# Weights multiplied into the gathered rows of four steps at a time, in the edge stage of a graph attention layer

**Profile.** One profiled execution on the slowest core, in us unless ns is written; L12 is line 12 of the kernel. 1 busy time (PEld: TensorE's weight loads), 2 busy tenths in 40 slices (PEclk: granted clock), 3 DMA queues, 4 the chain that ended last, 5 costly groups with the idle time before them and its releaser, 6 DMA issues. The chain is left out here.

```text
span 1596.4 us, 30343 instructions
## 1 busy us (share of the span) xinstructions
PE 1403.2 (88%) x7286; PEld 968.9 (61%) x7287; DVE 1125.9 (71%) x2052; ACT 870.1 (55%) x2145; POOL 785.1 (49%) x787
## 2 busy tenths in 40 slices
PE   6979999999999999968999999976888899888871
PEld 2446777676776767743566688854555555555551
DVE  5359999999999999874344422224777778787767
ACT  1367777777777777740222122236666666666522
POOL 1146666666666666730000100017777777777723
PEclk9989999999999999988999999986999999999986
DMA  4347676767666676757000034433333333333551
GB/s 151 106 138 194 192 194 192 191 197 186 201 189 198 190 198 187 183 148 262 1 1 1 0 137 138 155 129 106 105 105 102 105 105 100 103 104 104 98 47 64
DMA packets 156730, 211.76 MB, mean 133 GB/s; under 512 B 65476, under 2 KB 116872, under 8 KB 156168
## 3 DMA queue, kind: packets, MB, share of 16 engines
q0 software_dynamic: 45056, 139.90, 32.5%
q1 hardware_dynamic: 108216, 64.97, 14.1%
q10 hardware_dynamic: 3408, 6.29, 1.1%
HBM read 181.66 MB, written 29.43 MB: 132 GB/s over the span
## 5 line engine op out<-in xcount | busy, mean ns | idle before, releaser
L640 POOL DMA_INDIRECT G<-A_table,ixr x352 | 391.9, 1113 | 202.1 <-DVE hb L682 95.5
L1228 POOL DMA_INDIRECT G<-L_table,tab_ix x352 | 350.0, 994 | 262.4 <-SPq L1219 153.9
L1495 PE MATMUL pw<-G,ohf 128*128 128x264 f32 x704 | 232.0, 427 | 34.0 <-DVE G L1261 33.7
L778 PE MATMUL pz<-w1e,ep 128*128 128x512 f32 x704 | 234.4, 414 | 8.6 <-DVE G L674 7.5
L674 DVE TENSOR_TENSOR G<-pz,G 128x1024 f32<-128x1024 f32 x176 | 214.9, 1221 | 29.7 <-PE pz L780 14.2
L780 PE MATMUL pz<-B,ohT 128*128 x704 | 219.2, 393 | 0.0
L792 PE MATMUL pp<-hb,oh 128*128 128x512 f32 x616 | 175.0, 406 | 32.7 <-DVE hb L682 32.7
L682 DVE SCALAR_TENSOR_TENSOR hb<-G,hb 128x1024 fp32r<-128x1024 f32 x154 | 188.0, 1221 | 2.0
L1495 PEld LDWEIGHTS pw<-G,ohf 128*128 128x128 f32 x704 | 116.3, 196 | 91.1 <-DVE G L1261 44.2
L737 ACT ACTIVATE hb<-G 128x1024 fp32r<-128x1024 f32 x154 | 161.1, 1046 | 3.4 <-DVE G L674 3.4
L792 PEld LDWEIGHTS pp<-hb,oh 128*128 128x128 f32 x616 | 110.6, 189 | 82.1 <-DVE hb L682 41.1
(11 more groups left out here) (215 smaller groups left out, 2152.2 us busy)
## 6 DMA issues: line engine op xcount, KB each, us to landing
ef<-in_efT SPq DMA_DIRECT2D x178, 128.0 KB, 3.3
L_table<-row SPq DMA_DIRECT2D x20, 1056.0 KB, 4.6
G<-A_table,ixr POOLq DMA_INDIRECT x352, 4.0
G<-L_table,tab_ix POOLq DMA_INDIRECT x352, 2.8
A_table<-Ab ACTq DMA_DIRECT2D x20, 256.0 KB, 2.0
meta_b<-in_meta SPq DMA_DIRECT2D x184, 4.0 KB
xTs<-in_xT SPq DMA_DIRECT2D x1, 2560.0 KB, 10.4
xs<-in_x SPq DMA_DIRECT2D x1, 2560.0 KB, 19.3
```

Source lines behind the costliest of these rows:

```text
L640: pool.indirect_dma_start(G[:, j % GR, :], None, A_dram, bass.IndirectOffsetOnAxis(ap=ixr[:, j:j + 1], axis=0)).then_inc(g_in[j % GR], 16)
L778: mm(z, ep[:, j // CE % 2, j % CE * P:(j % CE + 1) * P], m.w1e[:, w, :], start=(w == 0), stop=False)
L1228: pool.indirect_dma_start(G[:, n % 2, j, :], None, T_dram, bass.IndirectOffsetOnAxis(ap=m.tab_ix[:, t:t + 1], axis=0)).then_inc(g_in[n % 2 ...
L1495: last = mm(pw[:, j // 2 % 2, 0:ROW], ohf[:, 1 - b, j, :], G[:, 1 - b, j, :], start=(j % 2 == 0), stop=(j % 2 == 1))
```

**Timings so far.**

- time before, median of 3 runs: 1598.55 us (1596.52 to 1600.09)
- profiled execution, its own time: 1598.16 us
- its span in the trace: 1596.4 us
- TensorE matmul busy: 1403.2 us (88%)
- VectorE busy: 1125.9 us (71%), 2052 instructions
- ScalarE busy: 870.1 us (55%)
- GpSimd busy: 785.1 us (49%)
- granted TensorE clock, mean: 0.964 of full speed

**Reference program.**

```python
h_all = jnp.einsum('nf,rof->rno', x, W).reshape(r, n, h, d)
h_src = h_all[edge_type, src]
h_dst = h_all[edge_type, dst]
scores = jnp.einsum('ehd,hd->eh', h_src, attn_src) + jnp.einsum('ehd,hd->eh', h_dst, attn_dst)
scores = jnp.where(scores > 0, scores, NEG_SLOPE * scores)
amax = jnp.maximum(jax.ops.segment_max(scores, dst, num_segments=n), 0.0)
w = jnp.exp(scores - amax[dst])
denom = jax.ops.segment_sum(w, dst, num_segments=n) + 1e-12
w = w / denom[dst]
msg = h_src * w[..., None]
out = jax.ops.segment_sum(msg, dst, num_segments=n)
```

**Change tried.** CH is the number of steps that one multiply covers. `messages(k)` of VectorE multiplies CH steps of 32 x 8 values, so 128x512 before and 128x1024 after. Where j % CH == CH - 1, VectorE issues the multiply of the next CH steps: before at j = 1, 3, 5, ... 13, after at j = 3, 7 and 11, and in both at j = 0 for the first. TensorE waits for a multiply at every CH-th step.

```diff
             FILL = {0: 6, 4: 2, 6: 2, 10: 1, 12: 4, 14: 2}
-            CH = 2
+            CH = 4
             SCO = 5
```

**Outcome.** The edit cost 1.5% of the run time.

The kernel after takes 1621.26 us (median; 1616.71 to 1625.12) against 1598.03 us before: a ratio of 1.0153, with a 95% interval of 1.0137 to 1.0169. It is 23 us slower, where 1601.8 us and at most 1606 us were forecast.

A forecast was written before the change was run, and what follows sets the result against it. The second edge stage's chain and gather stream were taken to run at nearly one pace. Of 8 us chain growth, waits absorb most; 2 to 3 us slip and 1 us at the end make plus 3 us: 1601.8 us, range 1598 to 1606.

The forecast's parts named there:

- VectorE's saved work is worth little: Second edge stage: halving the multiplies saves 13.6 us of VectorE work over 22 groups, little of it reaching the end.
- At the group's start TensorE, and the multiply by the mask with it, come 0.53 us later: Group's start: TensorE waits 0.53 us more for the longer multiply, and the second multiply by the mask moves with it.
- The scores come out 0.1 us earlier, because the multiply ahead of them is gone: Each group's scores: about 0.1 us earlier despite the later start, since no multiply stands ahead of them any more.
- The step maxima come 0.53 us later: Step maxima of a group: the multiply ahead of them stays and is longer, so they start 0.53 us later.
- The chain grows by 0.4 us a group: Hand-offs between engines in a group of 16 steps: net about 0.4 us longer, 8 us in 20 groups.
- Waits for gathers absorb most of it, and the gathers slip by 2 to 3 us: Early groups' waits take some 3 us of growth, the last scores' 5.36 us wait more; gathers slip 2 to 3 us.
- The way to the other side, 1593 us: Rival: chain gains 0.62 us of saved work a group, last gathers land earlier; faster by over 0.2% given 0.11.

**Why the prediction was wrong.**

**The main cause.** One long multiply for four steps, in place of two, makes a group's chain of hand-offs between the engines about 1.5 us longer: at three hand-offs what stands behind a multiply comes about 0.5 us later, and the multiply that left the place ahead of the scores gave nothing back there. With three of 16 gathers left out, so that gathers set nothing, the new order took 1612.24 us and the old one 1580.14 us: 32.1 us, or 22.05 against 20.53 us a group. About 1.1 us of the 1.5 us are the order itself: groups of the new order in which TensorE's clock stayed at 2.4 GHz took 21.65 us. About 0.4 us go with falls of that clock to 1.2 GHz, which came in 11 of 14 groups of the new order and in none of the old. In the whole kernels 23 us of the 32.1 us show, because the old order had more to lose to gathers: leaving the three out freed 19.0 us there (1599.12 to 1580.14), and 9.0 us in the new one (1621.26 to 1612.24). The gather stream, held up by the long multiplies, runs at nearly the same longer pace: with the chain eased by one wait in place of 16 a group still took 22.07 us.

**VectorE's saved work is worth little.** Right. The multiplies fell from 119.2 to 107.7 us busy, nothing of it reached the end, and VectorE is idle in 31% of the span after.

**At the group's start TensorE, and the multiply by the mask with it, come 0.53 us later.** Right in kind: 0.64 us with fewer gathers, and the sum behind that multiply added 0.15 us. In groups whose clock stayed at 2.4 GHz it was 0.44 us, and nothing at the sum; the rest goes with the clock, which no step of the prediction had. TensorE's granted clock was 0.94 over 14 groups of that run against 1.00 in the old order. Ahead of the falls TensorE had mostly sat idle for 2.0 to 2.4 us at the group's start, waiting for the first multiply; in the old order this idle time was 1.3 to 1.85 us.

**The scores come out 0.1 us earlier, because the multiply ahead of them is gone.** This step failed. With fewer gathers they came 0.78 us later (0.64 and 0.15 less 0.01), and 0.43 us later in groups at full clock: the 0.62 us counted as gained there were 0.01 us. The multiply had stood over the time in which VectorE works off its waits for the 16 gathers of the group, each on a semaphore of its own; the profile of before showed only 0.17 to 0.18 us that stuck out, as idle time with no releaser. Without the multiply 0.89 us stood bare in most groups, with 13 gathers 0.72 us. With one wait in place of 13 the idle time was 0.14 us and the kernel 13.7 us faster (1612.24 to 1598.54 us).

**The step maxima come 0.53 us later.** Right: 0.53 us. The prediction had nothing behind them; the multiply ahead of the node maxima put these off by another 0.53 us, and 0.42 us came back where a multiply left ahead of the next hand-off.

**The chain grows by 0.4 us a group.** It grew by 1.5 us (22.05 against 20.53 us a group with fewer gathers). The missing term is above all the 0.62 us of the multiply that was counted as gained ahead of the scores. About 0.4 us more go with the clock. About 0.2 us came behind the step maxima (0.53 and 0.09 less 0.42 us), which were put at nothing, and 0.1 us less than forecast at the group's start.

**Waits for gathers absorb most of it, and the gathers slip by 2 to 3 us.** Half right. Some of the chain's growth was absorbed: 23 of 32 us show. But the last scores waited 5.98 us for gathers, not less than the 5.36 us of before, so the gathers slipped at least as far as the chain did, not by 2 to 3 us. What had been left out is that the multiplies act on the gathers: GpSimd's 352 issues took 378.6 us instead of 350.0 us, since an issue that meets a multiply ends 0.82 us after the multiply does. That brought the gather stream to nearly the chain's new pace. Beside the longer chain it cost nothing more: with each multiply split into two halves back to back the issues were back at 354.2 us, and the kernel took 1622.65 us. But it stood in the way once the chain was eased: with one wait in place of 16 the kernel took 1627.57 us, with VectorE waiting 30.1 us for gathers, and with halves and one wait together 1614.18 us.

**The way to the other side, 1593 us, with the saved work gained in each group.** It did not come about: the chain grew, since the time of the removed multiply stayed as idle time ahead of the scores.

Three things stay open. With one wait alone the kernel was 6 us slower than after, and why it wasn't just equal was not tried; in its trace the 14 groups were faster, 22.07 against 22.34 us, and the time was lost in the last two groups, whose gathers were late. In all kernels with 16 gathers the last group's scores waited 5 to 9 us for gathers. In the trace of before this lies in the transfers and not in their issue: from 1510 to 1540 us the DMA engines were 93% busy with gathers at 80 GB/s, and a gather landed 9.7 us after its issue began (median), where from 1450 to 1490 us they were 39% busy at 104 GB/s and it landed after 2.8 us. Why these last transfers are slow was not tried. And falls of the clock came in every run of the new order, but no run changed the order with the clock held.

**What to carry to other kernels.**

Merging instructions of an engine that isn't full can cost more than it saves where an instruction that another engine waits for stands behind the merged one, as here; count for each hand-off what its engine must finish first, not the busy time. Before counting a removed instruction as a gain, look at what its time was covering: a tiny idle time ahead of an instruction with many waits may be the part that sticks out, and the rest may become bare. And when two loops run at one pace, an edit that eases only one may show nothing, as both such edits did here; ease both, or take one out altogether, to see what each costs. Where a change moves idle times of TensorE, compare groups at the same granted clock before putting the difference down to the order.

**What the runs showed of the hardware.**

Waits that are already met are not free on VectorE. Ahead of the scores, with gathers that had landed over 1 us before, VectorE was idle for 0.89 us at 16 waits, 0.72 us at 13 and 0.14 us at one: 0.05 to 0.06 us for each wait more. An instruction in flight ahead of them hides them: with a multiply of 0.69 us there, 16 waits left 0.17 us of idle time.

A multiply by VectorE with both operands in SBUF holds up GpSimd's issue of a gather, which reads its row numbers from SBUF: 61 of the 62 issues over 1.0 us in the kernel after ended 0.81 to 0.83 us after a multiply's end, and the longest took 1.98 us where one that meets nothing takes 0.95 us. With each multiply as two halves of 0.69 us back to back, the issues took 354.2 us in all, against 378.6 us with the whole multiplies and 350.0 us before. The Trainium skill, page SBUF — State Buffer, section Who interferes with whom, says that a VectorE instruction with two SBUF inputs contends with a GpSimd instruction that reads SBUF. By that rule a held issue goes on when the multiply ends, and the trace agrees, with 0.82 us between the two ends.

A fall of TensorE's clock cost about half a microsecond of the group in which it came: with 13 gathers, groups of the new order took 22.1 to 22.2 us where the granted clock was at 1.2 GHz for a part (mean 0.92) and 21.6 to 21.7 us where it stayed at 2.4 GHz.
